# A recommendation tower: a wait before nearly every gather group, and the last turn's weights loaded again instead of added up

## The chip, the cores and the metric

The kernel runs on one core of one Trainium2 chip. The metric is the device time of one execution in microseconds (us); the kernel before has a median of 389.43 us over three runs (389.07 to 390.91).

## The reference

There are 2048 samples. Each has a dense feature vector of 128 numbers and 26 ids, each an index into its own table of rows of 128 numbers (13 tables have 1000 rows, one has 125,000). With the dense vector in front that makes 27 vectors per sample. The reference takes all 351 inner products of two different vectors, appends the dense vector (479 numbers), and sends this through three layers:

```
e = stack([tbl_f[ids[:, f]] for f in range(26)], axis=1)
z = upper triangle of einsum('bfd,bgd->bfg', [dense, e], [dense, e])
h = concatenate([z, dense], axis=1)          # 2048 x 479
h = relu(h @ W_top1 + b_top1)                # 479 x 512
h = relu(h @ W_top2 + b_top2)                # 512 x 256
y = h @ W_top3                               # 256 x 1
```

Everything is in fp32.

## The kernel before, in words

The work is cut into 8 turns (0 to 7) of 256 samples, each turn into two tiles t = 0, 1 of 128 samples. There are five streams of instructions, one per engine, ordered among themselves by semaphores only.

Of the tables, 12 of 1000 rows are "hot": they are held in SBUF, and their rows are picked by matmuls with a onehot matrix that VectorE makes by comparing ids (L322). A hot table is held as a rounded part `hot_hi` and a rest `hot_lo`, so each hot table costs 16 matmuls of a turn (L553). The other 14 tables are read by indirect DMAs that GpSimd issues (L294), one per table and tile, 28 per turn. A gathered row block goes to `rows`; TensorE transposes it (L568). The features of a tile that aren't hot (dense and 14 gathered) form four groups g = 0 to 3 of 4, 4, 4, 3; the first holds the dense one, so the groups have 3, 4, 4, 3 gathers. A group is called (t,g) below. ScalarE copies all features to `feats` (L412).

Then come the grams: 128 small matmuls per half and tile (L579), one sample each. ScalarE copies half 0, VectorE half 1 (L302) to `gram`; SyncE's queue moves the pairs by nine DMAs of a tile to `pairs` (L202). The layers of a turn run inside the next one. Layer 1 uses the weights as `w1_hi` and `w1_lo`, with three matmuls for one product (L592 to L594). TensorE's order in a turn, written out in STEPS, is: hot units with the transposes of (0,0) to (0,3) between them, hot units, the first half of layer 1, grams of tile 0, transposes of (1,0), the second half of layer 1, (1,1) and (1,2) back to back, layer 2 (L669), the first hot table of the next turn, (1,3), layer 3 (L677), grams of tile 1.

GpSimd goes through the groups in the order (0,0) to (1,3). Before a group it waits for its place in `rows` to be free: for tile 1 the transposes of the same group of tile 0, for tile 0 those of tile 1 of the turn before. There is one `rows` buffer for both tiles. Before (0,1) it waits for all grams of the turn before, before (1,3) for the grams of tile 0. In turns 1 to 7, before the groups in PAUSES, it also waits until all gathers but the last of the group before have landed (`wait_landed`; the last one of a group has a semaphore of its own).

The last turn's layers come after the loops (`last_layers`), in plain fp32: they need the weights in one piece, `w1_whole`, which lies over the places of hot tables 1 to 3 in `lows` and can be written only when the last hot matmul of turn 7 is done (`hot_done`). VectorE makes it by adding `w1_hi` and `w1_lo` (L375), 2048 columns, and TensorE waits for that before its first matmul of `last_layers`.

SyncE's order in a turn is: the dense rows of tile 1, half of the next turn's ids, a wait for the gram copies of tile 0, their nine moves, the other half of the ids, the next dense rows, a wait for the gram copies of tile 1, their moves.

Of the kernel before, what the change touches and what calls it, by code (L numbers as in the profile page):

```python
# [8 lines left out]
def dlrm_tower(nc, ids, dense, tables, ident, hot_ids, hot_tables, hot_rows, w1, b1, w2, b2, w3, out):  # L9


    fp32 = mybir.dt.float32
# [3 lines left out]
    ALU = mybir.AluOpType  # L16
    ACT = mybir.ActivationFunctionType

    P = 128
    TILES = ids.shape[1]  # L20
    TURNS = TILES // 2
    NC = len(tables)
    NH = len(hot_tables)
# [16 lines left out]
    GROUPS = [list(range(g, min(g + 4, NR))) for g in range(0, NR, 4)]  # L40
    NG = len(GROUPS)
    IDS_A = SLOTS

    PAUSES = [(0, 2), (1, 0), (1, 2)]

    HOT = [[f, f + 1] for f in range(0, NH - 2, 2)] + [[NH - 2], [NH - 1]]

# [20 lines left out]
    with ctx:  # L68
# [3 lines left out]
        def sem(name):  # L72
            return ctx.enter_context(nc.semaphore(name))
# [8 lines left out]
        w1_lo = nc.alloc_sbuf_tensor_at("w1_lo", [P, ZC + 1, N1], fp32r, offset=at + NH * HC * D * 4)  # L82

        whole = lows[:, HC * D:HC * D + (ZC + 1) * N1 + SB]
        w1_whole = whole[:, 0:(ZC + 1) * N1].rearrange("p (c n) -> p c n", n=N1)
# [66 lines left out]
        relu_out = sem("relu_out")  # L152
        y_out = sem("y_out")
        stored = sem("stored")
        w1_whole_made = sem("w1_whole_made")
        last_layer1_done = [sem(f"last_layer1_done{t}") for t in range(2)]
        last_layer2_done = [sem(f"last_layer2_done{t}") for t in range(2)]
        last_layer3_done = sem("last_layer3_done")
# [24 lines left out]
        def wait_gathered(eng, s, t, g):  # L183

            eng.wait_ge(gathered[t][g], 16 * (sum(f > 0 for f in GROUPS[g]) - 1) * (s + 1))
# [23 lines left out]
        @block.sync  # L209
        def _(sp):  # L210
            def load_ids(s, part):
                a, b = ((0, IDS_A), (IDS_A, NH))[part]
                if s > 0:
                    sp.wait_ge(compared, NH * (s - 1) + b)
                sp.dma_start(ids_b[:, a:b, :].rearrange("p f b -> p (f b)"),
                             hot_ids[s:s + 1, a * SB:b * SB].to_broadcast([P, (b - a) * SB])).then_inc(
                                 ids_in[part], 16)

            def load_dense(s, t):
                wait_rows_free(sp, s, t, 0)  # L220
                sp.dma_start(rows[:, 0, :], dense[2 * s + t, :, :]).then_inc(dense_in[t], 16)

            def wait_gram(s, t):
                if s == 0 and t == 0:
                    sp.wait_ge(zeroed, 1)
                elif t == 0:

                    sp.wait_ge(mlp_b, 2 * s - 1)
                for h in range(2):
                    sp.wait_ge(gram_out[h], 4 * (2 * s + t + 1))  # L230

            def load_table(f):
                src = hot_tables[f].rearrange("(p c) d -> p c d", c=HC)
                for a, b in ((0, 112), (112, HP_ROWS)):
                    sp.dma_start(hot_raw[a:b, f, :, :], src[a:b, :, :]).then_inc(raw_in[f], 16)  # L235

            sp.dma_start(hot_rows_sb[0:HP_ROWS, :], hot_rows).then_inc(hot_rows_in, 16)
            sp.dma_start(idx[:, :, :], ids).then_inc(idx_in, 16)
            sp.dma_start(ident_sb[:, :], ident).then_inc(ident_in, 16)
            load_ids(0, 0)  # L240
            load_table(0)
            load_table(1)
            load_table(2)
            load_dense(0, 0)
            load_table(3)
            load_ids(0, 1)
            for f in range(4, NH):
                load_table(f)
            sp.dma_start(w1_raw, w1.rearrange("(c p) n -> p c n", p=P)).then_inc(raw_w1_in, 16)
            sp.dma_start(w2_sb[:, :, :], w2.rearrange("(c p) n -> p c n", p=P)).then_inc(weights_in, 16)  # L250
            sp.dma_start(w3_sb[:, :], w3).then_inc(weights_in, 16)
            sp.dma_start(b1_sb[:, :], b1).then_inc(weights_in, 16)
            sp.dma_start(b2_sb[:, :], b2).then_inc(weights_in, 16)

            for s in range(TURNS):
                load_dense(s, 1)
                if s + 1 < TURNS:
                    load_ids(s + 1, 0)
                wait_gram(s, 0)
                move_pairs(sp, 0, PIECES)  # L260
                if s + 1 < TURNS:
                    load_ids(s + 1, 1)
                    load_dense(s + 1, 0)
                wait_gram(s, 1)
                move_pairs(sp, 1, PIECES if s + 1 < TURNS else LAST_HERE)
            sp.wait_ge(y_out, TURNS)
            sp.dma_start(out, y).then_inc(stored, 16)
            sp.wait_ge(stored, 16)

        @block.gpsimd  # L270
        def _(pool):
            def wait_landed(s, t, g):

                if g > 0:
                    wait_gathered(pool, s, t, g - 1)
                elif t == 1:
                    wait_gathered(pool, s, 0, NG - 1)

            pool.wait_ge(idx_in, 16)
            for s in range(TURNS):  # L280
                for t in range(2):
                    for g, features in enumerate(GROUPS):
                        wait_rows_free(pool, s, t, g)
                        if s > 0 and (t, g) in PAUSES:
                            wait_landed(s, t, g)
                        if s > 0 and t == 0 and g == 1:

                            pool.wait_ge(gram_done[1], 2 * s)
                        if s > 0 and t == 1 and g == NG - 1:

                            pool.wait_ge(gram_done[1], 2 * s + 1)
                        for f in features:
                            if f > 0:
                                pool.indirect_dma_start(  # L294
                                    out=rows[:, f, :], out_offset=None, in_=tables[f - 1],
                                    in_offset=bass.IndirectOffsetOnAxis(ap=idx[:, 2 * s + t, f - 1:f], axis=0),
                                ).then_inc((gathered_last if f == features[-1] else gathered)[t][g], 16)

        @block.vector
        def _(dve):  # L300
# [47 lines left out]
            def turn(s, first, last):  # L348
                for f in range(SLOTS, NH):
                    compare(s, f, first)  # L350
                    if first and f not in WHOLE:
                        rest(f)
                if first:
                    for f in WHOLE[:3]:
                        rest(f)
                    dve.wait_ge(w1_rounded, 1)
                    nc.vector.tensor_tensor(w1_lo[:, :, :].rearrange("p c n -> p (c n)"),
                                            w1_raw.rearrange("p c n -> p (c n)"),
                                            w1_hi[:, :, :].rearrange("p c n -> p (c n)").bitcast(fp32),
                                            ALU.subtract).then_inc(w1_split, 1)  # L360
                else:
                    rest_of_pairs(s - 1)

                compare(s + 1, 0, False, not last)
                copy_gram(dve, copy, 1, s, 0, first)
                if first:
                    for f in WHOLE[3:]:
                        rest(f)
                if not last:
                    compare(s + 1, 1, False)  # L370
                    compare(s + 1, 2, False)
                if last:

                    dve.wait_ge(hot_done, NH * TURNS)
                    nc.vector.tensor_tensor(w1_whole.rearrange("p c n -> p (c n)"),  # L375
                                            w1_hi[:, :, :].rearrange("p c n -> p (c n)").bitcast(fp32),
                                            w1_lo[:, :, :].rearrange("p c n -> p (c n)").bitcast(fp32),
                                            ALU.add).then_inc(w1_whole_made, 1)
                    copy_dense(s)
                else:  # L380
                    rest_of_dense(s)
                if not last:
                    compare(s + 1, 3, False)
                copy_gram(dve, copy, 1, s, 1, first)
# [139 lines left out]
        def _(pe):  # L524
# [107 lines left out]
                return mm  # L632

            def last_layers():
                pe.wait_ge(w1_whole_made, 1)
                pe.wait_ge(dense_split, TURNS)
                pe.wait_ge(feats_out, U * TURNS)
                pe.wait_ge(relu_out, RELUS * (TURNS - 1))
                last_dense(0)
                last_pairs(0)  # L640
                last_layer2(0)
                last_dense(1)
                pe.wait_ge(gram_out[0], 8 * TURNS)
                last_layer3(0)
                last_pairs(1)
                pe.wait_ge(y_out, TURNS - 1)
                last_layer2(1)
                last_layer3(1).then_inc(last_layer3_done, 1)
# [140 lines left out]
```

## Time and profile before

| | |
|---|---|
| median of three runs | 389.43 us |
| the profiled execution's own time | 389.43 us |
| its span, first to last instruction | 387.6 us |
| around the span | 1.8 us |
| mean granted TensorE clock | 0.987 |
| granted TensorE clock from 109 to 115 us (the lower level, 1.2 GHz) | 0.50 |
| PE, matmuls busy | 356.0 us, 92% |
| DVE busy | 283.1 us, 73% |
| POOL busy | 224.1 us, 58% |
| ACT busy | 158.5 us, 41% |
| mean DMA rate | 86 GB/s |

PE is TensorE's matmuls, PEld its weight loads, DVE VectorE, ACT ScalarE, POOL GpSimd, SPq SyncE's issue of DMAs. All times of rows count from the span's start. Turn 7 runs from about 328 to 371 us, turn 6 from 285 to 328, turn 4 from 198 to 242, turn 1 from 62 to 112. A line such as L294 is a line of the kernel before.

### The profile page before, as it was taken

The numbers are of one execution on the slowest core, as the hardware profiler recorded it, in microseconds if no ns is written. First come the engines' busy times: TensorE is split into PE (matmuls) and PEld (weight loads), VectorE is DVE, ScalarE is ACT, GpSimd is POOL, SyncE is SP. The second block draws the span as 40 slices with busy tenths as digits, with TensorE's granted clock in tenths as the row PEclk, the third lists the DMA queues.
The fourth block names the chain that finished last, engine by engine and source line by source line (L and its number), as shares of the span: only waits on it lengthen the run. The fifth ranks groups of instructions, "written<-read, shape, count | busy, mean of one in ns | idle before, by whom it ended". The sixth has DMA issues, their size and how long they took to land.

```text
span 387.6 us, 14627 instructions
## 1 busy us (share of the span) xinstructions
PE 356.0 (92%) x6468; PEld 336.2 (87%) x6468; DVE 283.1 (73%) x197; ACT 158.5 (41%) x270; POOL 224.1 (58%) x228
## 2 busy tenths in 40 slices
PE   0999778998959999999999989999999999999995
PEld 0888768997859998999989988999989988998894
DVE  3999999992749927994869845993969756992440
ACT  2456532343423444434542454344433354334422
POOL 5747653666426764567735765666736763766500
PEclk9999989999969999999999999999999999999999
DMA  6999213412223112321223214221233113211100
GB/s 186 282 278 300 84 33 95 104 42 53 64 71 98 47 47 65 102 84 47 66 93 90 47 47 121 60 82 48 64 100 93 47 52 104 74 47 49 46 20 2
DMA packets 22607, 33.30 MB, mean 86 GB/s; under 512 B 6111, under 2 KB 14943, under 8 KB 22587
## 3 DMA queue, kind: packets, MB, share of 16 engines
q1 hardware_dynamic: 15234, 18.26, 16.3%
q0 software_dynamic: 7168, 14.69, 14.6%
q8 instruction: 13, 0.21, 0.2%
q10 hardware_dynamic: 186, 0.09, 0.1%
q14 instruction: 6, 0.05, 0.0%
HBM read 29.93 MB, written 0.01 MB: 77 GB/s over the span
## 4 chain that ended last, share of the span: by engine, by line
PE 71%; DMA 10%; issue 7%; POOL 5%; SPq 3%; ACT 1%; POOLq 1%; DVE 1%; DVEq 0%
PE psum L553 35%; PE psum L579 11%; PE psum L568 6%; PE psum L669 5%; POOL rows L294 5%; DMA lows<-table 4%; DMA rows<-table,idx 4%; PE psum L592 3%; PE psum L593 3%; PE psum L594 3%; PE psum L541 2%; PE psum L677 2%; SPq L235 2%; POOLq L68 1%; SPq L202 1%
## 5 line engine op out<-in xcount | busy, mean ns | idle before, releaser
L294 POOL DMA_INDIRECT rows<-table,idx x224 | 223.9, 999 | 140.0 <-issue 63.1
L322 DVE TENSOR_TENSOR onehot<-ids_b,psum 125x2048 fp32r<-125x2048 int16 x97 | 216.2, 2279 | 5.9 <-DMA ids_b<-hot_ids 5.5
L412 ACT ACTIVATE feats<-psum 128x512 f32<-128x512 f32 (+2 forms) x120 | 79.6, 710 | 133.2 <-PE psum L553 110.1
L553 PE MATMUL psum<-onehot,hot_hi 125*128 125x256 f32 x736 | 109.4, 292 | 1.7 <-issue 1.2
L553 PE MATMUL psum<-onehot,hot_lo 125*128 125x256 f32 x736 | 103.3, 283 | 0.0
L553 PEld LDWEIGHTS psum<-onehot,hot_hi 125*128 125x128 f32 x736 | 95.5, 191 | 3.6 <-issue 1.9
L302 DVE COPY gram<-psum 26x416 f32<-26x416 f32 x64 | 37.4, 584 | 82.3 <-PE psum L579 80.8
L553 PEld LDWEIGHTS psum<-onehot,hot_lo 125*128 125x128 f32 x736 | 95.3, 192 | 0.0
L579 PEld LDWEIGHTS psum<-feats 128*26 128x26 f32 x4096 | 41.3, 103 | 19.2 <-issue 15.4
L579 PE MATMUL psum<-feats 128*26 128x26 f32 x4096 | 46.6, 193 | 12.1 <-issue 8.6
L412 ACT ACTIVATE gram<-psum 26x416 f32<-26x416 f32 (+1 forms) x72 | 35.6, 494 | 21.4 <-PE psum L579 11.5
L568 PE MATMUL psum<-ident_sb,rows 128*128 128x128 f32 x240 | 36.5, 277 | 3.2 <-issue 2.5
L457 ACT ACTIVATE h<-psum,b_sb 128x256 f32<-128x256 f32 x42 | 17.6, 472 | 42.9 <-PE psum L594 29.8
L568 PEld LDWEIGHTS psum<-ident_sb,rows 128*128 128x128 f32 x240 | 27.2, 141 | 4.6 <-issue 4.0
L541 PE MATMUL psum<-onehot,lows 125*128 125x256 f32 x80 | 20.2, 410 | 10.1 <-DVE onehot L322 9.6
L541 PEld LDWEIGHTS psum<-onehot,lows 125*128 125x128 f32 x80 | 16.2, 208 | 12.7 <-issue 9.5
L669 PE MATMUL psum<-h,w_sb 128*128 128x256 f32 x112 | 25.3, 379 | 0.0
L592 PE MATMUL psum<-pairs_hi,w_hi 126*128 126x256 f32 (+1 forms) x84 | 23.7, 282 | 0.0
L593 PE MATMUL psum<-pairs,w_hi 126*128 126x256 f32 (+1 forms) x84 | 23.6, 281 | 0.0
L594 PE MATMUL psum<-pairs_hi,w_lo 126*128 126x256 f32 (+1 forms) x84 | 23.4, 279 | 0.0
L669 PEld LDWEIGHTS psum<-h,w_sb 128*128 128x128 f32 x112 | 20.7, 190 | 2.5
L412 ACT ACTIVATE hot_hi<-lows 125x1024 fp32r<-125x1024 f32 x12 | 12.6, 1054 | 17.6 <-DMA lows<-table 17.6
(37 smaller groups left out, 172.3 us busy)
## 6 DMA issues: line engine op xcount, KB each, us to landing
lows<-table SPq DMA_DIRECT2D x12, 448.0 KB
ids_b<-hot_ids SPq DMA_DIRECT2D x8, 512.0 KB
rows<-table,idx POOLq DMA_INDIRECT x224, 2.5
ids_b<-hot_ids SPq DMA_DIRECT2D x8, 256.0 KB, 3.7
rows<-dense SPq DMA_DIRECT2D x16, 64.0 KB, 3.6
lows<-w SPq DMA_DIRECT2D x1, 1024.0 KB, 23.3
lows<-table SPq DMA_DIRECT2D x12, 52.0 KB
pairs<-gram SPq DMA_DIRECT2D x16, 39.0 KB
```

The costliest lines, as they stand in the source:

```text
L294: pool.indirect_dma_start(out=rows[:, f, :], out_offset=None, in_=tables[f - 1], in_offset=bass.IndirectOffsetOnAxis(ap=idx[:, 2 * s + t, ...
L302: return nc.vector.tensor_copy(o, x)
L322: nc.vector.tensor_tensor(onehot[f % SLOTS][0:HP_ROWS, :, :], ids_b[0:HP_ROWS, f:f + 1, :].to_broadcast([HP_ROWS, HC, SB]), psum[0:HP_ROWS ...
L412: return nc.scalar.activation(o, x, ACT.Copy)
L541: mm = nc.tensor.matmul(psum[:, bank, m * SB:(m + 1) * SB], hot_raw[0:HP_ROWS, f, c, :], onehot[f % SLOTS][0:HP_ROWS, c, :].bitcast(fp32), ...
L553: mm = nc.tensor.matmul(psum[:, bank, m * SB:(m + 1) * SB], part[0:HP_ROWS, f, c, :], onehot[f % SLOTS][0:HP_ROWS, c, :], start=(part is h ...
L568: mm = nc.tensor.transpose(psum[:, bank, m * P:(m + 1) * P], rows[:, f, :], ident_sb[:, :])
L579: mm = nc.tensor.matmul(psum[32 * q:32 * q + NJ, GP[h], k * NJ:(k + 1) * NJ], feats[:, t, n, 0:NJ], feats[:, t, n, 1:NF], start=True, stop ...
L592: nc.tensor.matmul(o, w_hi, x_hi, start=(n == 0), stop=False)
L593: nc.tensor.matmul(o, w_hi, x_lo, start=False, stop=False)
L594: return nc.tensor.matmul(o, w_lo, x_hi, start=False, stop=(n == ZC))
L669: mm = nc.tensor.matmul(psum[:, HP[0], m * SB:(m + 1) * SB], w2_sb[:, c, m * P:(m + 1) * P], h1[:, c, :], start=(c == 0), stop=(c == C1 - 1))
```

## The change

There are two parts. PAUSES goes, and in turns 1 to 7 the wait for landed gathers is called before every group; its helper now does something for (0,0) (it waits for the last group of the turn before) and nothing for (1,0), where it waited for (0,3). And `w1_whole` is no more made by VectorE: SyncE loads the weights from HBM once more, 1 MB, when `hot_done` has reached its last value, between the dense rows and the first moves of pairs of turn 7; TensorE waits for that transfer.

```diff
--- before.py
+++ after.py
@@ -40,8 +40,6 @@
     GROUPS = [list(range(g, min(g + 4, NR))) for g in range(0, NR, 4)]
     NG = len(GROUPS)
     IDS_A = SLOTS
-
-    PAUSES = [(0, 2), (1, 0), (1, 2)]
 
     HOT = [[f, f + 1] for f in range(0, NH - 2, 2)] + [[NH - 2], [NH - 1]]
 
@@ -152,7 +150,7 @@
         relu_out = sem("relu_out")
         y_out = sem("y_out")
         stored = sem("stored")
-        w1_whole_made = sem("w1_whole_made")
+        whole_w1_in = sem("whole_w1_in")
         last_layer1_done = [sem(f"last_layer1_done{t}") for t in range(2)]
         last_layer2_done = [sem(f"last_layer2_done{t}") for t in range(2)]
         last_layer3_done = sem("last_layer3_done")
@@ -256,6 +254,9 @@
                 load_dense(s, 1)
                 if s + 1 < TURNS:
                     load_ids(s + 1, 0)
+                else:
+                    sp.wait_ge(hot_done, NH * TURNS)
+                    sp.dma_start(w1_whole, w1.rearrange("(c p) n -> p c n", p=P)).then_inc(whole_w1_in, 16)
                 wait_gram(s, 0)
                 move_pairs(sp, 0, PIECES)
                 if s + 1 < TURNS:
@@ -273,15 +274,15 @@
 
                 if g > 0:
                     wait_gathered(pool, s, t, g - 1)
-                elif t == 1:
-                    wait_gathered(pool, s, 0, NG - 1)
+                elif t == 0:
+                    wait_gathered(pool, s - 1, 1, NG - 1)
 
             pool.wait_ge(idx_in, 16)
             for s in range(TURNS):
                 for t in range(2):
                     for g, features in enumerate(GROUPS):
                         wait_rows_free(pool, s, t, g)
-                        if s > 0 and (t, g) in PAUSES:
+                        if s > 0:
                             wait_landed(s, t, g)
                         if s > 0 and t == 0 and g == 1:
 
@@ -370,12 +371,6 @@
                     compare(s + 1, 1, False)
                     compare(s + 1, 2, False)
                 if last:
-
-                    dve.wait_ge(hot_done, NH * TURNS)
-                    nc.vector.tensor_tensor(w1_whole.rearrange("p c n -> p (c n)"),
-                                            w1_hi[:, :, :].rearrange("p c n -> p (c n)").bitcast(fp32),
-                                            w1_lo[:, :, :].rearrange("p c n -> p (c n)").bitcast(fp32),
-                                            ALU.add).then_inc(w1_whole_made, 1)
                     copy_dense(s)
                 else:
                     rest_of_dense(s)
@@ -632,7 +627,7 @@
                 return mm
 
             def last_layers():
-                pe.wait_ge(w1_whole_made, 1)
+                pe.wait_ge(whole_w1_in, 16)
                 pe.wait_ge(dense_split, TURNS)
                 pe.wait_ge(feats_out, U * TURNS)
                 pe.wait_ge(relu_out, RELUS * (TURNS - 1))
```

## Rows read from the trace of the kernel before

**Rows 1.** The page: busy times by engine; shares of the chain ended last.

```profile
PE 356.0 (92%) x6468; PEld 336.2 (87%) x6468; DVE 283.1 (73%) x197; ACT 158.5 (41%) x270; POOL 224.1 (58%) x228
...
PE 71%; DMA 10%; issue 7%; POOL 5%; SPq 3%; ACT 1%; POOLq 1%; DVE 1%; DVEq 0%
```

**Rows 2.** The chain in order of time (start, us, what): the last gather.

```profile
363.33 3.36 DMA rows<-table,idx
```

**Rows 3.** Timeline (start us, us, [idle before <-releaser]), POOL, turn 7.

```profile
341.39 0.94 POOL L294 DMA_INDIRECT rows<-table,idx  x1 [0.30 <-issue]
343.50 0.94 POOL L294 DMA_INDIRECT rows<-table,idx  x1 [1.17 <-DMA rows<-table,idx]
...
349.75 0.95 POOL L294 DMA_INDIRECT rows<-table,idx  x1 [0.30 <-issue]
...
353.08 0.94 POOL L294 DMA_INDIRECT rows<-table,idx  x1 [1.13 <-DMA rows<-table,idx]
...
356.82 0.94 POOL L294 DMA_INDIRECT rows<-table,idx  x1 [0.30 <-issue]
358.25 0.94 POOL L294 DMA_INDIRECT rows<-table,idx  x1 [0.48 <-issue]
359.49 3.53 POOL L294 DMA_INDIRECT rows<-table,idx  x1 [0.30 <-issue]
```

**Rows 4.** Timeline, PE and DVE, turn 7.

```profile
346.09 0.49 PE L568 MATMUL psum<-ident_sb,rows 128*128 128x128 f32 x3
...
349.26 1.10 PE L553 MATMUL psum<-onehot,hot_lo 125*128 125x256 f32 x8
...
359.94 2.27 DVE L375 TENSOR_TENSOR lows<-w_hi,w_lo 128x2048 f32<-128x2048 f32 x1
...
360.15 1.04 PE L568 MATMUL psum<-ident_sb,rows 128*128 128x128 f32 x8
...
366.91 0.31 PEld L568 LDWEIGHTS psum<-ident_sb,rows 128*128 128x128 f32 x3 [0.58 <-issue]
366.92 0.54 PE L568 MATMUL psum<-ident_sb,rows 128*128 128x128 f32 x3 [0.39 <-DMA rows<-table,idx]
```

**Rows 5.** Timeline, POOL and PE, turn 6; POOL's restart in turn 7.

```profile
314.98 0.94 POOL L294 DMA_INDIRECT rows<-table,idx  x1 [0.30 <-issue]
...
317.56 1.04 PE L568 MATMUL psum<-ident_sb,rows 128*128 128x128 f32 x8
...
328.20 0.94 POOL L294 DMA_INDIRECT rows<-table,idx  x1 [4.78 <-PE psum L579]
```

**Rows 6.** Timeline, POOL and PE, turn 4.

```profile
206.81 0.94 POOL L294 DMA_INDIRECT rows<-table,idx  x1 [2.11 <-DMA rows<-table,idx]
...
213.30 0.65 PE L568 MATMUL psum<-ident_sb,rows 128*128 128x128 f32 x4 [0.27 <-DMA rows<-table,idx]
...
230.04 0.95 POOL L294 DMA_INDIRECT rows<-table,idx  x1 [0.30 <-issue]
...
232.60 0.63 PE L568 MATMUL psum<-ident_sb,rows 128*128 128x128 f32 x4 [1.16 <-issue]
```

**Rows 7.** Gathers' landing at 356, 252, 10:35; ids load; last: busy, DMA, GB/s.

```profile
DMA to landing us min/median/max: 2.5/2.5/2.5
...
DMA to landing us min/median/max: 3.7/3.7/3.7
...
DMA to landing us min/median/max: 5.9/7.2/8.3
...
252.37 0.42 SPq L215 DMA_DIRECT2D ids_b<-hot_ids  x1
...
18.00:22.00 4.00, 4.00 (x26) 3.72 (x25) 4.00 (x4) 1.06 (x1) 2.70 (x3) 1.00 1.05 283
```

**Rows 8.** Timeline, PE, turn 1: the clock's lower level after a hole.

```profile
110.61 1.23 PE L579 MATMUL psum<-feats 128*26 128x26 f32 x84 [4.00 <-issue]
111.95 2.07 PE L553 MATMUL psum<-onehot,hot_hi 125*128 125x256 f32 x8
```

## The prediction

> **What bounds the kernel now.** I read the page's busy times first, then the shares of the chain that ended last, then that chain in order of time, then the timelines of GpSimd (POOL), TensorE (PE), VectorE (DVE) and SyncE's queue turn by turn. PE is busy 92% of the span and holds 71% of the chain [rows 1]; the reader is to see that PE issues nearly without holes, so the time is PE's work plus the few places where PE stands still. The chain also shows DMA 10% and POOL 5%: these are gathers, and the question is where PE really waits for one. The last piece of POOL's chain is the last gather of the program, which lands 3.36 us after 363.33 [rows 2]; PE's transposes at 366.92 had waited 0.39 us for it, its weight loads 0.58 us by the same view [rows 4]. Otherwise gathers hold PE up in turn 4 only: the transposes of group (1,2) start at 232.60, after 1.16 us of PE idle, and the last gather of the group was issued at 230.04 and took 2.5 us to land, 232.54 in all. POOL was late there because its wait before group (0,2) had lasted 2.11 us [rows 6], against 1.17 and 1.13 at such waits of turn 7 [rows 3]. The profile lists that hole as "issue", but the times fit the gather; [rows 6] has a second one, 0.27 us at 213.30.
>
> How near the other gathers are to PE I take as a margin: when the transposes could start, less the issue of the group's last gather, less 2.5 us of landing [rows 7]. Group (1,2) is the second half of the eight transposes of tile 1, so its need is their start plus 0.44 us (half of 1.04, less overlap). Turn 6: 317.56 + 0.44 - 314.98 - 2.5 = 0.5 us [rows 5]. Turn 7: 360.15 + 0.44 - 356.82 - 2.5 = 1.3 us [rows 3, 4] (turns 3 and 5 are alike, turns 1 and 2 have more). Group (0,3) of turn 7: 346.09 - 341.39 - 2.5 = 2.2 us [rows 3, 4]. The tile's last group is only hurried at the very end.
>
> **The waits on POOL.** There were three per turn, before groups (0,2), (1,0), (1,2). Each now stands before every group but (1,0), for which the new helper does nothing: five added, one taken away, in turns 1 to 7. One such wait turns a gap of 0.30 us between two gathers into 1.17 or 1.13 [rows 3], so 0.8 us. Queued behind it are only later gathers; who waits for these is PE's transposes. POOL is resynchronised once a turn, before (0,1), by the end of PE's grams: 4.78 us of idle in turn 7 [rows 5]. So the sum is made from there: (0,3) comes 0.8 later, (1,0) at its old time (one added, one removed), (1,1) and (1,2) 0.8 later, (1,3) about 1.4 (its gap of 0.48 [rows 3] grows to 1.1), and (0,0) about 2.3. The 2.3 us lie in the 4.78 of idle, and nothing is carried into the next turn. (0,3) has 2.2 us for its 0.8. What is short is (1,2): in turns 1, 2, 3, 5 the margin holds; in turn 6 it is 0.5, PE stands 0.3 us; in turn 4 it is already gone, PE stands 0.8 us more. If the delay of turn 4 were an accident of one execution, this term would be 0; if each of the turns 3 to 7 had it, 5 x 0.8 = 4 us. I take what the profiled execution shows: **+0.8 + 0.3 = 1.1 us**.
>
> **The weights by DMA instead of an addition.** The DVE addition of 2.27 us at 359.94 goes [rows 4]. DVE is not on the path there, but POOL is: the gather beside it took 3.53 us in place of 0.94 [rows 3]. Taken alone, the end of PE's wait for it is worth the **0.6 us** of its weight loads' idle, not the 2.6 us by which POOL was held, since PE was busy until then with the preceding hot unit. Bounds: 0 if the gather is late in another way, 0.6 if not.
>
> What comes in is one transfer of 1024 KB on SyncE's queue, issued when the last matmul of hot table 11 is done, 349.26 + 1.10 = 350.36 [rows 4]. Behind it on that queue stand only the wait for the grams and the moves of pairs, ten microseconds later, and PE wants the weights after the last grams, at about 370, so neither its issue nor its own landing is a term (it would have to take 20 us). Its price is what it does to gathers that share the 16 engines. No row of before has such a burst in mid-kernel; the nearest is the load of ids at 252.37, a quarter as large (256 KB): the gather issued beside it landed after 3.7 us, not 2.5, so +1.2 us [rows 7]. In the opening, with the engines full for long (283 GB/s), gathers landed after 7.2 us in the median, +4.7 [rows 7]. The bounds are these two. Working: 1024 KB at 283 GB/s is 3.7 us; the ids load began to move data about 1.1 us after its issue, so this one is on the engines from 351.6 to 355.3. The third gather of (1,1), at 349.75 + 0.8 = 350.55, would have landed at 353.05. Behind the burst it lands at about 355.4: **+2.35 us**, the value that I take. That landing is exactly what POOL waits for before (1,2) (it did so before: 353.08 [rows 3]). So the last gather of (1,2) is issued at 356.82 + 0.8 + 2.35 = 359.97, lands at 362.5, and PE, which wants it at 360.59, stands **1.9 us**. Group (1,3) then starts at about 362.0, its last gather at 364.5 lands (3.36 us, as before) at 367.9, and PE now wants it at 366.3 + 1.9 = 368.2: just hidden, so the 0.6 us are kept.
>
> The Trainium skill has a rule against this step: "DMA: Bandwidth & Descriptors", on arbitration, says that each engine serves its queues in turn, packet by packet. By it a gather would not wait for the burst. The ids row (+1.2 us beside a quarter of the bytes) disagrees at this scale, but one row is thin; it is rival B.
>
> **Sum.** 1.1 + 1.9 - 0.6 = +2.4 us on the profiled execution's own 389.43 us, which is the median of the runs shown: **391.8 us**. All later work (grams, their copies, moves of pairs, last layers) is unchanged and follows PE.
>
> **Rivals.** About 0.5% (2 us) is what a measurement can tell from no change: under 387.5 is faster, over 391.4 slower.
> B, the gathers pass the burst: the third gather is late by tenths only. Then (1,2) of turn 7 keeps its margin of 1.3 - 0.8, and the sum is 1.1 - 0.6: 389.9. For it: the burst is short; against it: the ids row.
> C, the burst costs only what the ids load did, +1.2: (1,2) lands at 361.3, a stall of 0.7, sum 1.1 + 0.7 - 0.6: 390.6. For it: gathers of that moment may have started before the burst.
> D, the stall of turn 7 grows (burst at 4.7, stall 4.2) and PE's clock falls: after 4.00 us of idle the first eight hot matmuls took 2.07 us [rows 8] at a granted clock of 0.50, where eight take 1.10 at full clock [rows 4]. Two such groups cost 1.9 us: 391.8 + 2.3 + 1.9 = 396.0. Against it: the hole of turn 4 [rows 6] brought no slower matmuls.
> E, the other side: the delay of turn 4 comes of too many gathers in flight (one landing late made POOL wait 2.11 us), and bounding them everywhere, as the change does, takes it away. Place: turn 4, price 1.16 + 0.27 us of PE idle, with the 0.6 us of the end: 387.2. It decides only if the burst is harmless as in B. Against it: the wait before (0,2), where the delay arose, was there before.
>
> **How the numbers follow.** Forecast 0.58 (own range 391.0 to 393.2, of it 0.10 under 391.4), B 0.18, C 0.12, D 0.07, E 0.05. Slower 0.48 + 0.07 = 0.55; within 0.5% 0.10 + 0.18 + 0.12 = 0.40; faster 0.05. The range reaches down through B, to 389.2, and up to 394.0, which leaves out E and most of D.
>
> **What would show it.** Right: in turn 7 a gather issued between 349.5 and 352 lands after 4 to 6 us, POOL's gap before (1,2) is 3 to 4 us, PE stands 1.5 to 2.5 us in the middle of its eight transposes, and the gather beside the old addition takes 0.94 us; in turns 3 and 5 nothing; the gaps between groups of POOL are 1.1 us at every group but (1,0). Wrong: landings of 2.5 to 3 us at the burst (B), a stall of PE in turns 3 or 5 (the margins misread), PE waiting at the last layers for the weights, or a longer hole at the opening of a group (0,g).

## The result and the profile after

The changed kernel takes 403.34 us in the median (402.62 to 403.60, 4 runs), the kernel before beside it 389.81. The ratio is 1.034, with a 95% interval of 1.029 to 1.038: slower by 13.5 us, where 2.4 were forecast. Slower was the likeliest case, but the time lies 9 us above the upper end of the range, 394.0.

The profiled execution of after has 403.27 us, with a span of 401.5. Lines of after that answer to those of before: gathers L295 (L294), hot matmuls L548 (L553), transposes L563 (L568), grams L574 (L579), layer 2 L664 (L669), the weights' load L259. From one start of a turn (PE's first hot matmul behind the grams) to the next the two traces have these lengths in us; the first column counts from the span's start, and turn 7 ends with PE's first matmul of the last layers:

| | to turn 3's start | turn 3 | turn 4 | turn 5 | turn 6 | turn 7 |
|---|---|---|---|---|---|---|
| before | 156.1 | 42.5 | 43.6 | 42.6 | 42.8 | 43.2 |
| after | 158.6 | 42.7 | 44.5 | 44.6 | 44.9 | 49.4 |
| more | 2.5 | 0.2 | 0.9 | 2.0 | 2.1 | 6.3 |

Of the first 2.5 us, 1.2 are there at the end of turn 0, whose instructions are the same; that part differs from run to run and is not explained here.

Where PE stood in turns 5 and 7 (timeline, PE: start, us, instruction, idle before it and what ended it):

```profile
265.56 0.54 PE L563 MATMUL psum<-ident_sb,rows 128*128 128x128 f32 x3 [1.11 <-DMA rows<-table,idx]
...
280.74 0.63 PE L563 MATMUL psum<-ident_sb,rows 128*128 128x128 f32 x4 [1.21 <-issue]
...
361.15 2.38 PE L574 MATMUL psum<-feats 128*26 128x26 f32 x256
...
366.85 0.60 PE L563 MATMUL psum<-ident_sb,rows 128*128 128x128 f32 x4
372.27 1.09 PE L563 MATMUL psum<-ident_sb,rows 128*128 128x128 f32 x4 [4.82 <-issue]
```

The first two lines are holes before (0,3) and (1,2); turns 4 and 6 of after have both. In before only turn 4 has such holes, 1.16 us before (1,2) and 0.27 us before (0,2) [rows 6]. The last two are turn 7: the eight transposes that stood together in [rows 4] are torn apart by 4.82 us.

POOL's gathers in turn 5, from (0,1) to (0,3), and in turn 7 about (1,2) (timeline, POOL):

```profile
246.60 0.94 POOL L295 DMA_INDIRECT rows<-table,idx  x1 [2.70 <-DMA rows<-table,idx]
...
252.84 0.94 POOL L295 DMA_INDIRECT rows<-table,idx  x1 [1.55 <-PE psum L563]
...
256.60 0.94 POOL L295 DMA_INDIRECT rows<-table,idx  x1 [0.31 <-issue]
260.32 0.94 POOL L295 DMA_INDIRECT rows<-table,idx  x1 [2.78 <-DMA rows<-table,idx]
...
359.68 0.95 POOL L295 DMA_INDIRECT rows<-table,idx  x1 [0.30 <-issue]
360.93 0.95 POOL L295 DMA_INDIRECT rows<-table,idx  x1 [0.30 <-issue]
365.02 0.94 POOL L295 DMA_INDIRECT rows<-table,idx  x1 [3.14 <-DMA rows<-table,idx]
...
368.77 0.94 POOL L295 DMA_INDIRECT rows<-table,idx  x1 [0.30 <-issue]
```

The reader is to see the gaps: 2.78 us before (0,3), where 1.1 had been counted, and at the head, before (0,1), 2.70 us that end with a DMA. In [rows 5] this was 4.78 us that ended with PE's grams. But PE's grams still nearly release POOL here: they ended at 245.58, 1.0 us before the gather at 246.60, and in turn 7 of before that distance was 0.8 us (327.41 to 328.20). So POOL leaves this point only about 0.2 us later than the grams alone would let it; its delay arises inside the turn, behind it. The 1.55 us before (0,2) are put down to PE, but the gather that the wait reads, issued at 249.09, landed 3.0 us later, 0.8 us before POOL went on. The 3.14 us at 365.02 are the burst's.

The burst itself and the clock (stretches of turn 7: length, busy time of PE, PEld, DVE, ACT and POOL, each with its count, PEclk, DMA share, GB/s):

```profile
361.00:362.00 1.00, 1.00 (x102) 0.87 (x103) 0.00 (x0) 0.75 (x2) 0.88 (x1) 1.00 1.04 406
362.00:363.00 1.00, 1.00 (x140) 1.00 (x129) 0.00 (x0) 0.60 (x2) 0.00 (x0) 1.00 1.09 416
...
371.00:372.00 1.00, 0.00 (x0) 0.00 (x0) 0.00 (x0) 0.00 (x0) 0.72 (x1) 0.58 0.17 44
372.00:374.00 2.00, 1.73 (x6) 1.59 (x7) 0.00 (x0) 0.60 (x2) 1.67 (x2) 0.50 0.37 99
...
376.00:378.00 2.00, 2.00 (x6) 1.56 (x6) 0.00 (x0) 0.00 (x0) 0.00 (x0) 0.50 0.00 0
```

The transfer runs at 406 to 416 GB/s and is over in some 3.5 us. PE then stands for 4.82 us; at the end of this hole the granted clock falls to 0.50 (1.2 GHz), and layer 2 (the chain of waits, start, us, what) takes 5.80 us:

```profile
367.52 2.51 DMA rows<-table,idx
370.03 2.24 issue
372.27 1.09 PE psum L563 x4
373.36 5.80 PE psum L664 x16
```

In the chain of before the same sixteen matmuls have 3.46 us (turn 6):

```profile
318.60 3.46 PE psum L669 x16
```

So 2.3 of the 6.3 us of turn 7 are the clock in layer 2, and 4.8 the hole. Half a microsecond more is the clock in the four transposes, and against it the grams of tile 0 take 1.3 us less than in before (2.38 us, where before has 3.72).

### The profile page after: what moved, and what is told of

Same layout as the page of the kernel before. It is cut to its first block and busy times, and to the rows that moved or that the text cites. A ratio compares the mean times of both kernels' runs of the same rounds, so it can differ in the third digit from the quotient of the medians.

```text
span 401.5 us, 14641 instructions
## 1 busy us (share of the span) xinstructions
PE 360.9 (90%) x6468; PEld 340.3 (85%) x6468; DVE 280.9 (70%) x196; ACT 159.7 (40%) x270; POOL 219.3 (55%) x228
## 5 line engine op out<-in xcount | busy, mean ns | idle before, releaser
L295 POOL DMA_INDIRECT rows<-table,idx x224 | 219.1, 978 | 154.7 <-issue 60.7
L407 ACT ACTIVATE feats<-psum 128x512 f32<-128x512 f32 (+2 forms) x120 | 80.5, 709 | 144.1 <-PE psum L548 115.8
L548 PE MATMUL psum<-onehot,hot_hi 125*128 125x256 f32 x736 | 110.9, 295 | 1.3 <-issue 1.2
L548 PE MATMUL psum<-onehot,hot_lo 125*128 125x256 f32 x736 | 104.0, 285 | 0.0
L548 PEld LDWEIGHTS psum<-onehot,hot_hi 125*128 125x128 f32 x736 | 97.5, 195 | 2.9 <-issue 1.9
L548 PEld LDWEIGHTS psum<-onehot,hot_lo 125*128 125x128 f32 x736 | 96.0, 193 | 0.0
L574 PEld LDWEIGHTS psum<-feats 128*26 128x26 f32 x4096 | 40.3, 103 | 18.5 <-issue 14.7
L574 PE MATMUL psum<-feats 128*26 128x26 f32 x4096 | 44.8, 193 | 12.4 <-issue 9.6
L563 PE MATMUL psum<-ident_sb,rows 128*128 128x128 f32 x240 | 38.8, 286 | 12.2 <-issue 9.0
L563 PEld LDWEIGHTS psum<-ident_sb,rows 128*128 128x128 f32 x240 | 28.1, 146 | 15.2 <-issue 11.9
L664 PE MATMUL psum<-h,w_sb 128*128 128x256 f32 x112 | 27.7, 405 | 0.0
L664 PEld LDWEIGHTS psum<-h,w_sb 128*128 128x128 f32 x112 | 22.5, 207 | 3.2
L588 PE MATMUL psum<-pairs,w_hi 126*128 126x256 f32 (+1 forms) x84 | 23.6, 281 | 0.0
```

The source lines that it names most:

```text
L295: pool.indirect_dma_start(out=rows[:, f, :], out_offset=None, in_=tables[f - 1], in_offset=bass.IndirectOffsetOnAxis(ap=idx[:, 2 * s + t, ...
L407: return nc.scalar.activation(o, x, ACT.Copy)
L548: mm = nc.tensor.matmul(psum[:, bank, m * SB:(m + 1) * SB], part[0:HP_ROWS, f, c, :], onehot[f % SLOTS][0:HP_ROWS, c, :], start=(part is h ...
L563: mm = nc.tensor.transpose(psum[:, bank, m * P:(m + 1) * P], rows[:, f, :], ident_sb[:, :])
L574: mm = nc.tensor.matmul(psum[32 * q:32 * q + NJ, GP[h], k * NJ:(k + 1) * NJ], feats[:, t, n, 0:NJ], feats[:, t, n, 1:NF], start=True, stop ...
L588: nc.tensor.matmul(o, w_hi, x_lo, start=False, stop=False)
```

## The experiments

All ratios are against the kernel before on the same chip, since its own median moved between 391.4 and 392.2. A difference in us is the ratio's. PAUSES is the list of groups with a wait; where (0,0) stands in it, the helper waits for the last group of the turn before, as in the change.

**The two parts alone.** The seven waits, with the addition as before:

```diff
-    PAUSES = [(0, 2), (1, 0), (1, 2)]
+    PAUSES = [(0, 0), (0, 1), (0, 2), (0, 3), (1, 1), (1, 2), (1, 3)]
```

> The seven waits of the changed kernel on POOL, with the weights made by VectorE's addition as before. Theory W (POOL's round trips have become longer than PE's turn: the new wait before (0,3) reads the landing of a gather that shares the engines with the ids load, its gap is 2.8 us and not 1.1, so PE stands at (0,3) and (1,2) in turns 4 to 7): 2 us in each of turns 5, 6 and 7 and 1 us in turn 4, and about 1 us elsewhere, 389.8 + 7 to 9 = 397 to 399. Rival B (the 1 MB burst with the clock that falls after it is the whole loss): under 391.

Measured: ratio 1.0105 (1.003 to 1.018), +4.1 us; the medians lie 5.3 us apart. The load of the change, with the three waits of before (the addition goes, and TensorE waits for the transfer, as in the change):

```diff
+                    sp.wait_ge(hot_done, NH * TURNS)
+                    sp.dma_start(w1_whole, w1.rearrange("(c p) n -> p c n", p=P)).then_inc(whole_w1_in, 16)
```

> The weights loaded by DMA, the waits on POOL as before. Theory W: the burst holds POOL's wait before (1,2) of turn 7 for about 2 us more; POOL is not late otherwise, so PE stands 1 to 2 us there and the clock holds; less 0.6 us at the end: +0.5 to +2, 390.5 to 392. Rival B: the stall of 4.8 us and the slow clock are there as in the changed kernel, +6 to +7, 396.

Measured: 0.997 (0.993 to 1.001), no difference. So the parts cost +4.1 and about 0 us alone and 12 to 13 together; neither of the two explanations on record has room for the missing 7 to 9. The rival that the burst is everything is out. The size of the waits' part was over-expected too. POOL of the run with the load alone, about the burst (timeline):

```profile
355.48 0.95 POOL L297 DMA_INDIRECT rows<-table,idx  x1 [0.30 <-issue]
356.73 0.94 POOL L297 DMA_INDIRECT rows<-table,idx  x1 [0.30 <-issue]
359.41 0.94 POOL L297 DMA_INDIRECT rows<-table,idx  x1 [1.74 <-DMA rows<-table,idx]
```

Here the load was issued at 356.1, behind the third gather, 355.48, on which the wait hangs; that gather landed after 3.2 us, the gap is 1.74 us, 0.6 over [rows 3], and PE has no hole in that turn. In after the load was issued at 358.41, together with the second gather (358.43), and the third followed at 359.68: POOL had come late into the burst.

**Which wait costs.** All but the one before (0,3), and the three of before with that one added, both with the addition:

```diff
+    PAUSES = [(0, 0), (0, 1), (0, 2), (1, 1), (1, 2), (1, 3)]
```

> As the run with the waits alone, but no wait before (0,3), for either of them (1,0) has none too. Theory W: the long gap beside the ids load goes, POOL saves 2.5 us of each turn against that run, and PE waits in no turn but 4: 390 to 391.5. A rival, that the number of waits counts (0.8 us each, whatever it is before): six sevenths of the loss stay, 396 to 398.

Measured: 1.004 (0.999 to 1.008).

```diff
+    PAUSES = [(0, 2), (0, 3), (1, 0), (1, 2)]
```

> The kernel before with one wait more, before (0,3), four in all. Theory W: POOL loses 2.5 us of each turn where the ids load meets the wait, of it 1.3 us lie in the margin of (1,2): +1 to +1.5 us in each of turns 3 to 7, 394 to 396. The rival by number: one wait more is 0.8 us, within the margin nearly everywhere, 390 to 391.

Measured: 1.008 (1.005 to 1.012). One wait at (0,3) alone costs 3.2 us; the six others together cost 1.4, if anything, so it isn't the number that counts. In the trace of this run the cost sits in turns 4 and 6 (45.0 us each), and turns 3, 5 and 7 have 42.4 to 42.8, so the forecast of a loss in each turn missed (timeline, POOL, before (0,3) of turns 4 and 5 and before (0,2) and (0,3) of turn 6):

```profile
212.97 0.94 POOL L296 DMA_INDIRECT rows<-table,idx  x1 [1.76 <-DMA rows<-table,idx]
...
255.33 0.94 POOL L296 DMA_INDIRECT rows<-table,idx  x1 [1.15 <-DMA rows<-table,idx]
...
292.74 0.94 POOL L296 DMA_INDIRECT rows<-table,idx  x1 [1.96 <-PE psum L570]
...
300.02 0.94 POOL L296 DMA_INDIRECT rows<-table,idx  x1 [2.60 <-DMA rows<-table,idx]
```

A wait costs 0.8 us when the gather that it reads is alone on the engines and up to 2.3 when other transfers run beside it. Which it meets shifts with POOL's lateness: the wait before (0,3) reads the third gather of (0,2). In turn 5 this was issued at 251.98, 1.2 us before the ids load (253.17), and the gap is 1.15; in turn 6 it was issued at 295.23, 0.35 us before that load (295.58), and the gap is 2.60. The gap of 1.96 before (0,2) had brought it there. That row names PE's transposes, which were long done; the wait reads a gather issued beside the moves of pairs.

**Whether they meet.** The changed kernel once more:

> The changed kernel once more, beside the next three on one chip. Alone, the waits gave +1.05% and the load nothing, together +3.4%. Theory I (they meet: the waits make POOL late, so in turn 7 the gather that its wait before (1,2) reads falls wholly into the burst, PE stands 4.8 us, its clock falls to 1.2 GHz for some 6 us): +3.4% again, 403 to 405, with a hole of 4 to 5 us in turn 7. Rival N (the +3.4% was another chip or moment): +1 to +1.5%, 395 to 397.

Measured: 1.030 (1.024 to 1.035), with a gap of 4.25 us on POOL and this hole before (1,2) of turn 7 (timeline, PE):

```profile
372.87 1.08 PE L563 MATMUL psum<-ident_sb,rows 128*128 128x128 f32 x4 [4.94 <-issue]
```

The rival of another chip is out. The same without the wait before (1,2):

```diff
+    PAUSES = [(0, 0), (0, 1), (0, 2), (0, 3), (1, 1), (1, 3)]
...
-                        if s > 0:
+                        if s > 0 and (t, g) in PAUSES:
                             wait_landed(s, t, g)
```

> The changed kernel without the wait before (1,2). Theory I: POOL no more waits for the gather that lies in the burst, 3.1 us of gap become 0.3; in turn 7 the hole shrinks from 4.8 to 2 us, since the burst still delays the group's first gathers a little, the clock holds (2.3 us), and turns 4 to 6 save 0.8 us each: 403.3 - 2.8 - 2.3 - 2.4 = 396. Rival P (the burst itself takes the engines from whatever gather is in flight, wait or no wait): the hole stays at 4 us, only 2 to 3 us are gained, 400 to 401.

Measured: 1.007 (1.004 to 1.010), 9 us less. No hole before (1,2) in any turn, turn 7 included, and turn 7 takes 42.7 us, 6.7 less than in after; turn 5 gains 1.9 us, and turns 4 and 6 half a microsecond each, as the wait is gone there too. The load is the same, issued at 353.82; only POOL no more waits for a gather that lies in it (before (1,1), (1,2) and (1,3) the gaps are 1.02, 0.30 and 1.07 us):

```profile
359.23 0.94 POOL L299 DMA_INDIRECT rows<-table,idx  x1 [0.30 <-issue]
360.48 0.95 POOL L299 DMA_INDIRECT rows<-table,idx  x1 [0.30 <-issue]
362.50 0.94 POOL L299 DMA_INDIRECT rows<-table,idx  x1 [1.07 <-DMA rows<-table,idx]
```

All waits kept, and the load held until those gathers have landed:

```diff
                     sp.wait_ge(hot_done, NH * TURNS)
+                    wait_gathered(sp, s, 1, 1)
```

> The changed kernel with one wait more on SyncE: the weights' load starts when the first three gathers of (1,1) of turn 7 have landed, so POOL's wait before (1,2) is not held by it; it still runs beside the gathers of (1,2). Theory I: POOL's gap before (1,2) is 1.1 and not 3.1 us, the hole 2.5 to 3, the clock holds: 403.3 - 2 - 2.3 = 399. Rival P: the delay moves to the gathers of (1,2), the hole stays over 4 us and the time at 402 to 404.

Measured: 1.015 (1.008 to 1.021), 6 us less than the changed kernel, from three executions of 396.97 to 399.33 us; a fourth took 403.85. In the profiled one the gap before (1,2) is 1.08 us, and turn 7 has no hole at all and takes 42.8 us, so there the delay did not only move. What the fourth lost isn't known. The profiled run has instead a hole of 1.97 us in turn 6, with the lower clock behind it (timeline, PE):

```profile
326.57 0.63 PE L569 MATMUL psum<-ident_sb,rows 128*128 128x128 f32 x4 [1.97 <-issue]
327.04 5.31 PE L670 MATMUL psum<-h,w_sb 128*128 128x256 f32 x16
```

**Less waiting with the load.** The waits before (0,2) and (1,2) only:

> The load as in the change, and POOL's waits before (0,2) and (1,2) only, two in place of the three of the kernel before. Theory W: one wait less gives POOL 0.8 us before (1,1) to (1,3); PE's hole in turn 4 shrinks by 0.8 and the end keeps its 0.6: -0.3 to -0.5% against before, 388.0 to 388.7. Rival (the waits keep gathers from delaying each other or the moves of pairs, which is what they were for): same as before or slower.

Measured: 0.998 (0.995 to 1.001). The same with the load held as above:

> POOL's waits before (0,2) and (1,2) only, and the weights' load held on SyncE until the first three gathers of (1,1) of turn 7 have landed. In the run with two waits the gap before (1,2) was 1.55 us there, with no hole of PE behind it. So theory W expects the gap at 1.1 and the time as in that run, -0.2% (-0.5 to 0). Rival: the burst costs something even there, and the time is 0.3% lower than that run's.

Measured: 0.999 (0.996 to 1.001). Neither tells anything from no change. With no waits on landed gathers at all:

```diff
+    PAUSES = []
```

> The load as in the change, no wait on landed gathers at all. Theory W: POOL gains 1.6 us a turn against the run with two waits and hides everything; PE was hardly waiting for gathers there, so -0.2 to -0.5% against before, near it. Rival (the waits have a use: with more gathers in flight each lands later, and the moves of pairs too): above before, by 1% or more.

Measured: 0.987 (0.982 to 0.991), 5 us faster than before, much more than expected and the contrary of the rival, by which the waits have a use.

**Without the wait before (0,3), with the load.**

> The changed kernel without the wait before (0,3), everything else as in it. Theory W with I: POOL saves 1.7 to 2.8 us of turns 4 to 6 and comes into turn 7 in step with PE; there it is 0.8 us earlier, so the third gather of (1,1) is issued at about the burst's beginning and the gap before (1,2) is 2 to 3 us; the hole is 1.5 to 2.5 us, not 4.9, and the clock may hold: +1 to +1.5% against before, 396 to 398. Rival (the burst costs 6 us whenever a wait reads it): +2.2%, 400 to 401.

Measured: 397.58, 399.21, 399.13 and 391.57 us, before 392.2 in the median. No interval comes of these, since they fall into two groups: three have the loss, one hasn't. In the profiled one, of the three, turns 5 and 6 lose 1.1 and 1.7 us to before (2.0 and 2.1 in after), but POOL still has 3.85 us before (1,2) of turn 7 and PE a hole of 4.83. There the third gather of (1,1) is 1.5 us late against before (23.6 us behind the turn's start, and 22.1), and turn 7 takes 47.8 us, 4.6 more. The times lie between forecast and rival; the hole is the rival's: it isn't smaller when POOL is less late.

**Whether only a transfer does this.** The seven waits with the addition, and the ids held until the first gathers of (0,2) have landed:

```diff
                 if s + 1 < TURNS:
+                    wait_gathered(sp, s, 0, 2)
                     load_ids(s + 1, 0)
```

> The seven waits with VectorE's addition (as e1), and one wait more on SyncE: the first part of the ids is loaded when the first three gathers of (0,2) have landed, so POOL's wait before (0,3) can't be held by it. Theory W (that wait is long because it meets the ids load): gaps of 1.1 us before (0,3) in turns 4 to 6 and not 1.7 to 2.8; of the +1.05% of e1 a half goes: +0.4 to +0.6%. Rival (the waits cost by their number, or by the moves of pairs): as e1, +1%.

Measured: 402.15, 393.17, 401.47 and 402.66 us, 1.024 in the medians, again in two groups. The gaps before (0,3) are 1.06 to 1.16 us in turns 4 to 6, as expected of a wait that meets nothing, but it doesn't make the kernel faster: in turns 5 to 7 gaps of 2.3 to 3.0 stay before (0,1) and (0,2). And turn 7 has the hole without any load of weights (timeline, POOL, DVE and PE):

```profile
365.07 3.37 POOL L297 DMA_INDIRECT rows<-table,idx  x1 [0.30 <-issue]
...
365.35 2.27 DVE L378 TENSOR_TENSOR lows<-w_hi,w_lo 128x2048 f32<-128x2048 f32 x1
...
365.89 0.60 PE L571 MATMUL psum<-ident_sb,rows 128*128 128x128 f32 x4
371.21 1.08 PE L571 MATMUL psum<-ident_sb,rows 128*128 128x128 f32 x4 [4.72 <-issue]
372.09 5.89 PE L672 MATMUL psum<-h,w_sb 128*128 128x256 f32 x16
```

The addition beside the last gather of (1,2) makes it 3.37 us long, as it did to one of (1,3) in [rows 3], and it lands 6.0 us after its start. The Trainium skill ("GPSIMD Engine Reference", key points) says that GpSimd shares its SBUF interfaces with VectorE, with contention where a VectorE instruction has two SBUF inputs; by that rule, the trace agrees: the onehot comparisons, one of whose inputs is in PSUM, leave the gathers at 0.94 us. To see whether the addition is the cause, it was moved behind:

```diff
+                    copy_dense(s)
+                    wait_gathered(dve, s, 1, NG - 1)
                     dve.wait_ge(hot_done, NH * TURNS)
                     nc.vector.tensor_tensor(w1_whole...
-                    copy_dense(s)
```

> The seven waits, the ids load behind (0,2), no load of weights; VectorE's addition moved behind copy_dense and held until the first two gathers of (1,3) of turn 7 have landed. Theory H (the hole in turn 7 is that of a late gather of (1,2), held for 2 to 3 us by whatever comes: burst or addition): no gather takes 3.4 us, the hole before (1,2) is 1 to 2.3 us and not 4.7, the clock holds, and against the same kernel with the addition in its old place (+2.4%) 5 to 6 us are gained: +0.8 to +1.1%. Rival (POOL is late by itself in that kernel, and the addition does nothing): the hole stays, +2.3%.

Measured: 1.0105 (1.007 to 1.014). No gather of turn 7 takes more than 0.95 us, and PE has no hole in that turn. The hole is that of a late gather of (1,2), whether a transfer or an addition holds it.

This run also tests the ids load. Its gaps before (0,3) are 1.0 to 1.1 us, yet its ratio is that of the seven waits alone, 1.0105, and turns 4 and 6 still take 44.5 and 44.7 us, behind gaps of 2.4 and 2.9 us before (0,2). So the rival by number, or by the moves of pairs, is as near to this as the ids load: what the whole set of waits costs isn't the ids load's doing alone. The interval of the waits alone is too wide to exclude a saving of half a per cent.

**What the gain without waits is.** The addition kept in its place, and no waits:

> The kernel before without any wait on landed gathers; the weights by VectorE's addition. Theory W: the gain of the run without waits and with the load (-1.33%) is mostly the waits', with fewer gathers beside the grams of tile 0 (a turn of 42.1 and not 42.6 us, grams of 3.25 and not 3.7 us): -0.9 to -1.3%. Rival: the gain came of taking the addition away, and this one is at -0.3% or nearer 0.

Measured: 0.991 (0.987 to 0.994). The load and no waits, a second time:

> The load and no waits, once more, beside the others: -1.3% again (-1.0 to -1.6), and at most 0.3% under the run with the addition.

Measured: 0.988 (0.983 to 0.993). No waits, and the addition moved behind as above:

> The kernel before without any wait on landed gathers, and the addition behind, held until the first two gathers of (1,3) have landed. With POOL early nothing waits for the gather that the addition holds, so it should be worth 0 to 0.5 us against the same without the move, and equal the run with the load: -1.1 to -1.3%. If it is slower than the load by over 0.3%, the addition now delays PE's last layers.

Measured: 0.988 (0.984 to 0.992). So the waits of the kernel before cost 0.9% by themselves. What load or moved addition add to that, 0.3%, lies within the intervals. In turns 3, 5, 6 and 7 the grams of tile 0 are 0.4 to 0.5 us shorter, which is the whole gain of turns 3 and 5. Turn 4, which gains 0.9 us, loses the holes of [rows 6], and turn 7, which gains 1.1, also the wait for the last gather. These two are from before and from the first run with no waits and the load, turn 5 (timeline, PE):

```profile
267.78 3.67 PE L579 MATMUL psum<-feats 128*26 128x26 f32 x256
```

```profile
266.89 3.25 PE L579 MATMUL psum<-feats 128*26 128x26 f32 x256
```

## Why the prediction was wrong

**The term of the waits** was mis-sized: 1.1 us on record, +4.1 measured for the waits alone. It took 0.8 us for each wait from two gaps of turn 7. But a wait costs what the landing of the gather before it takes. The added one before (0,3) reads the third gather of (0,2), and in turn 5 of after that was issued at 255.34, half a microsecond before the ids load (255.86): 2.78 us. The row with such a landing, 3.7 us instead of 2.5, stood in [rows 7] and was used for the burst alone. So the last gather of (0,3) starts 17.0 us behind the start of turn 5, where before has 13.8: 3.2 us late and not 0.8, against a margin of 2.2, and PE stands 1.11 us. The last gather of (1,2) is 3.2 us late too, and PE stands again, 1.21 us.

The step "nothing is carried into the next turn" held nearly. The 4.78 us of idle before (0,1) were used up, since (0,0) fell on the other ids load and the new wait before (0,1) reads it (2.70 us, ended by a DMA), but POOL starts (0,1) only 0.2 us late against PE's grams in turns 5 and 6 and 0.5 in turn 7. The loss arises anew in each turn. The text named the right place for the shortage, the margin of (1,2), overlooked (0,3), and named the case of every turn losing only as a bound; a stall of PE in turn 5 was one of its own signs of being wrong.

**The term of the burst.** Its effect on a landing was right: the two gathers of (1,1) issued at 358.43 and 359.68 landed after 5.1 and 4.6 us, so +2.6 and +2.1 with 2.35 on record, and the gap before (1,2) was 3.14 with 3 to 4 on record. The rule that rival B took from the Trainium skill ("DMA: Bandwidth & Descriptors", arbitration, queues served in turn) would, as the prediction read it, have had no such delay; the trace disagrees at this burst. The burst itself was faster than the 283 GB/s taken for it. Wrong was the stall that follows, 1.9 us on record and 4.82 measured. Counted from the turn's start, three pieces of the sum were off. The last gather of (1,2) was issued at 33.45 us (368.77 - 335.32), where 32.33 had been counted, 1.1 late. It landed after 3.4 us and not 2.5, beside the moves of pairs that begin at 367.05: 0.9. And PE was ready at 32.1 us and not 32.95, 0.8 early, because no gather began during its grams, which took 2.38 us. That makes 2.8 of the missing 2.9.

The third gather of (1,1) stands 24.4 us behind the start of turn 7 in after (359.68 - 335.32) and 22.1 in before (349.75 - 327.64): 2.3 us late and not 0.8. Half a microsecond of this was there at (0,1), and 1.05 came with the gap before (0,2), 2.07 us against 1.02. But in the second profile of the changed kernel it is 1.1 us late, near the 0.8 counted, with a landing and a gap that are longer still (5.7 and 4.25 us) and the hole of 4.94. So the lateness beyond 0.8 isn't what makes the hole. With the load alone, the same gather, issued 0.6 us before the load, landed after 3.2 us. The two terms were added as if independent. Alone they are +4.1 and about 0 us, together 12 to 13.

**The clock** was put into rival D with a chance of 0.07, on the ground that a hole of 1.2 us had not slowed the matmuls. A hole of 4.82 us did, for 2.3 us in layer 2, and it did again in each profile with such a hole (5.84, 5.89 and, in the run without the wait before (0,3), 4.66 us for layer 2 in the timelines, where a turn at full clock has 3.62). D had the right mechanism, but at 396.0 it was priced too low by 7 us, since it too stood on the 1.1 us for the waits.

**The addition taken away.** 0.6 us was claimed for the end. The run with the load alone gave between -0.7% and +0.1%, which doesn't contradict it and doesn't show it; PE has no hole at the end of that run's turn 7. That PE would not wait for the weights at the last layers was right in every run with the load.

**Rival E**, that bounding the gathers in flight would help, is refuted with its sign: in this kernel the waits cost time even where they were before, and without any wait the hole of turn 4 is gone too.

Not settled: the 2.5 us that after is behind at turn 3's start, of which 1.2 arise in turn 0; how the cost of the seven waits divides between the ids load, the moves of pairs and the mere number of waits; and why the run without the wait before (0,3) and the one with the ids held lose in three of four executions and not in the fourth. That POOL meets the burst or the addition in some executions and misses it in others would explain the last, but no trace of a fourth execution shows it.

## What to carry to other kernels

A wait on a DMA costs the landing that it finds, so look in the trace for what else is on the engines at that moment in every stage, and add up an issuing engine's gaps from the point where it was last released, group by group, before taking one price for every wait. When a change adds two delays to one chain, price them together: the margin that hides each is the same one. And before adding throttling waits, try the kernel with none: here that is 0.9 to 1.3% faster than the kernel before, and no version found is faster.

## What the hardware showed beside this

The grams of a tile, 256 matmuls of 26 columns, take longer the more gathers GpSimd begins beside them. Over all traces from turn 2 on the medians are 2.41 us with none, 2.9 with one, 3.3 with two and 3.7 with three; no run varied this alone. It is the 0.4 to 0.5 us that the grams are shorter without waits. A bulk transfer reached 416 GB/s in mid-kernel, against 283 in the opening. And in the run with the load held back a hole of 1.97 us was followed by the clock's lower level (1.2 GHz), with sixteen matmuls of 5.31 us, whereas holes of 1.0 to 1.7 us from turn 3 on were not, in any of the traces.
